# A block-scaled FFN and a low-rank expert layer on one core: rounding constant in one operation, weights' low halves by TensorE, a new order of the later batches

### What does this kernel compute?

```python
def cond(r, f, w, u, temb):                    # one per layer, k = v = f
    tf = sigmoid(sum(temb))
    decay = exp(-exp(w)) * (0.5 + 0.5 * tf)
    ek = exp(min(f, 30)); ekv = ek * f
    nf, df = scan(a * decay + ekv), scan(b * decay + ek)
    nb, db = the same two scans, reversed
    euk = exp(min(u + f, 30))
    base = sigmoid(r) * (nf + nb - ekv + euk * f) / max(df + db - ek + euk, 1e-8)
    return base * (0.8 + 0.2 * tf)

def q(t):                                      # blocks of 32 along the last axis
    s = max(max_abs(t) / 448, 1e-30)
    return s * float8_e4m3fn(t / s)

y = cond(x, f, w0, u0, c)
h = silu(q(y) @ q(gate_w).T) * (q(y) @ q(up_w).T)       # 512 -> 2048
x = x + q(h) @ q(down_w).T                              # 2048 -> 512
y = cond(x, f, w1, u1, c)
x = x + sum over the top 2 of 8 experts of p_e * (y @ A_e @ B_e)     # rank 128
```

### What does the change do?

- The rounding constant is made by one ScalarE operation (absolute value times 2^20 - 1), always into a PSUM bank; the lower bound is applied by VectorE's two rounding operations as a maximum.
- A weight's low half: TensorE takes the high half, scaled, off the transposed tile in the same PSUM bank, and ScalarE evicts what is left. VectorE did this before.
- The conditioning: the two start values of the first layer are made by ScalarE, both exponentials are limited by one VectorE operation, GpSimd no longer limits one of them, the clamp is folded into another VectorE operation and a ScalarE Relu. A new table says at which step each piece runs; y has two buffers in turn.
- Batches 1 and 2 run tile by tile (all four quarters of a token tile after each other), batch 3 in two pairs of quarters. The down products use two accumulator banks (`ps_o[k % 2]`) instead of four, and the sum with x is taken after each group. y tiles of the next batch stand six h units ahead of their first use.
- The banks `ps_t` and `ps_m` are taken in turn by all transposes. `split` has three buffers instead of two. The expert layer's loop is written out.

```diff
+def step_order():
+    steps = [(0, q, i) for q in range(4) for i in range(4)]
+    for b in (1, 2):
+        steps += [(b, q, i) for i in range(4) for q in range(4)]
+    for pair in ((0, 1), (2, 3)):
+        steps += [(3, q, i) for i in range(4) for q in pair]
+    return steps
...
-        after = (0, 1, 1, 1, 1, 2, 3) if j == 0 else (0, 1, 1, 2, 3, 4, 4)
+    after = [(0, 1, 1, 2, 1, 1, 2, 2, 3), (0, 1, 1, 2, 3, 4, 5, 12, 13)] + [(0, 1, 1, 2, 2, 3, 4, 4, 5)] * 3
...
         def constant_of(u):
-            return rr[:, u % 2, :] if u < STARTS[1] else ps_t[:, :]
+            return ps_o[2 + u % 2][:, :]
+        def turn(task):
+            return ps_turn[TURN_OF[task] % 2]
...
             def round_constant(u):
                 act.wait_ge(s_qp, u + 1)
-                nc.scalar.activation(rc[:, u % 2, :], qp[:, u % 4, :], ACT.Abs, scale=0.9375 / DOWN20,
-                                     saturate=False).then_inc(s_rc, 1)
-                act.wait_ge(s_rc, u + 1)
-                if u >= STARTS[1]:
-                    act.wait_ge(s_nq, u)
-                elif u >= 2:
+                if u >= 2:
                     act.wait_ge(s_nq, u - 1)
-                nc.scalar.activation(constant_of(u), rc[:, u % 2, :], ACT.Relu, scale=1.125, bias=nleast[:, 0:1])\
-                    .then_inc(s_rr, 1)
+                nc.scalar.activation(constant_of(u), qp[:, u % 4, :], ACT.Abs, scale=1.0 / DOWN20 - 1.0).then_inc(s_rc, 1)
...
             def round_up(u):
                 v.scalar_tensor_tensor(out=q, in0=constant_of(u), scalar=LEAST, in1=q,
-                                       op0=ALU.add, op1=ALU.add).then_inc(s_qt, 1)
+                                       op0=ALU.max, op1=ALU.add).then_inc(s_qt, 1)
...
-            def weight_low(u):                                   # VectorE
-                dve.wait_ge(s_tw_hi, W_OF[unit[1:]] + 1)
-                v.scalar_tensor_tensor(out=weight_home(unit, 1), in0=ps_t[:, :].rearrange("p (k t) -> p k t", k=4),
-                                       scalar=-(2.0 ** KW), in1=weight_home(unit, 0),
-                                       op0=ALU.mult, op1=ALU.subtract).then_inc(s_tw_lo, 1)
+            def weight_rest(u):                                  # TensorE
+                pe.wait_ge(s_tw_hi, W_OF[unit[1:]] + 1)
+                t.matmul(turn(unit)[:, :].rearrange("p (k t) -> p k t", k=4), back16[:, :], weight_home(unit, 0),
+                         start=False, stop=True, skip_group_check=True).then_inc(s_tw_sub, 1)
+            def weight_low(u):                                   # ScalarE
+                act.wait_ge(s_tw_sub, W_OF[unit[1:]] + 1)
+                nc.scalar.activation(weight_home(unit, 1), turn(unit)[:, :].rearrange("p (k t) -> p k t", k=4), ACT.Copy,
+                                     scale=-(2.0 ** KW)).then_inc(s_tw_lo, 1)
...
             def cond_a1(layer, j, c, b, moe=False):
-                v.tensor_tensor(ini[:, 1:2], fwd_d[:, T - 1:T], g, ALU.mult).then_inc(s_cd, 1)
+                if moe:
+                    v.tensor_tensor(ini[:, 1:2], fwd_d[:, T - 1:T], gb[:, layer, c, bass.ds(b, 1)], ALU.mult)
...
+            def cond_ini(layer, j, c, b, which):                 # ScalarE, first layer
+                nc.scalar.activation(ini[:, which:which + 1], fwd[:, T - 1:T], ACT.Copy,
+                                     scale=gb[:, layer, c, b:b + 1]).then_inc(s_ini, 1)
...
-                v.tensor_scalar(e, fwd_d[:, :], 1e-8, None, ALU.max).then_inc(s_cd, 1)
...
             def down(g):
-                split_product(ps_o[i][:, :], lambda a, k: hT[i][:, a, k, :], lambda c, k: wd[:, q, c, k, :],
-                              4, q == 0, q == NQ - 1, s_down)
+                if g == GROUPS[k][2] and k >= 2:
+                    pe.wait_ge(s_x1, k - 1)
+                split_product(ps_o[k % 2][:, :], lambda a, n: hT[g % 4][:, a, n, :], lambda c, n: wd[:, q, c, n, :],
+                              4, g == GROUPS[k][2], g == GROUPS[k][3], s_down)
...
-            with dve.Fori(1, NB - 1) as b:
+            for b in range(1, NB - 1):
                 experts(b, True)
```

More of the change, by code:

```diff
@@ L18, with group_order @@
 EVICT = 3
-BACK = 4
+LEAD = 6
 def weight_units(q):
     return [("w", m, q, r) for m in range(3) for r in range(4)]
-def unit_order():
+def step_order():
[5 more added lines that the diff above has]
+    return steps
+def group_order(steps):
+    groups = []
+    for n, (b, q, i) in enumerate(steps):
+        if b == 0 or not groups or groups[-1][:2] != (b, i):
+            groups.append((b, i, n, n))
+        else:
+            groups[-1] = groups[-1][:3] + (n,)
+    return groups
@@ L28, in unit_order @@
+def unit_order(steps):
     first = weight_units(0)
     units = first[:10] + [("y", 0, 0), first[10], ("y", 0, 1), first[11], ("y", 0, 2), ("y", 0, 3)]
[L30 to L48, removed]
+    begins, homes = [], []
+    for n, (b, q, i) in enumerate(steps):
+        for nb in range(1, 4):
+            for tile in range(4):
+                if n == max(steps.index((nb, 0, tile)) - LEAD, 13 + tile if nb == 1 else 0):
+                    units.append(("y", nb, tile))
+        if n % 16 == 0:
+            begins.append(len(units))
+        homes.append(len(units))
+        units.append(("h", b, q, i))
+        if b == 0 and q < 3:
+            units += weight_units(q + 1)[3 * i:3 * i + 3]
@@ L49, in conditioner_steps @@
+    return units, begins, homes
+STAGES = ("f", "x", "ft", "th", "a1", "a2", "a3", "ln", "b")
+def conditioner_steps(begins):
+    starts = [(0, 2, 4, 6), [begins[0] + 1 + 11 * c for c in range(4)]]
+    starts += [[begins[b] - 8 + 4 * c for c in range(4)] for b in range(1, 4)]
+    after = [(0, 1, 1, 2, 1, 1, 2, 2, 3), (0, 1, 1, 2, 3, 4, 5, 12, 13)] + [(0, 1, 1, 2, 2, 3, 4, 4, 5)] * 3
     plan = {stage: {} for stage in STAGES}
-    for j, chunks in enumerate(begins):
-        after = (0, 1, 1, 1, 1, 2, 3) if j == 0 else (0, 1, 1, 2, 3, 4, 4)
+    for j, chunks in enumerate(starts):
@@ L52, in conditioner_steps, with product_steps @@
         for c, step in enumerate(chunks):
-            for stage, lag in zip(STAGES, after):
+            for stage, lag in zip(STAGES, after[j]):
+                if j == 1 and c == 3 and lag == 12:
+                    lag = 6
                 plan[stage][step + lag] = (j, c)
     return plan
[L58 to L62, removed]
+def product_steps(units, homes, begins):
+    gates, ups, downs, sums = {}, {}, {}, {}
+    for n, u in enumerate(homes):
@@ L74, in adaln_ffn @@
+        wide = n < 12
+        down = u + (7 if wide else 4)
+        while down in downs:
+            down += 1
+        downs[down] = n
+    return gates, ups, downs
 def adaln_ffn(nc, x, f, cond, w0, u0, gate_w, up_w, down_w, w1, u1, router_w, moe_a, moe_b, out):
@@ L92, in adaln_ffn, with transposed @@
     KCW = 14
-    UNITS, STARTS = unit_order()
+    STEPS = step_order()
+    GROUPS = group_order(STEPS)
+    UNITS, BEGINS, HOMES = unit_order(STEPS)
     NU = len(UNITS)
-    LASTS = STARTS[-1]
-    COND = conditioner_steps(STARTS)
-    GATES, UPS = product_steps(UNITS)
+    LASTS = BEGINS[-1]
+    COND = conditioner_steps(BEGINS)
+    GATES, UPS, DOWNS = product_steps(UNITS, HOMES, BEGINS)
+    N_OF = {("h",) + step: n for n, step in enumerate(STEPS)}
+    GROUP_OF = {n: k for k, (_, _, a, z) in enumerate(GROUPS) for n in range(a, z + 1)}
+    LAST_OF = {(b, i): k for k, (b, i, _, _) in enumerate(GROUPS)}
+    SUMS = {u + 1: GROUP_OF[n] for u, n in DOWNS.items() if GROUPS[GROUP_OF[n]][3] == n}
+    def transposed():
+        order = []
+        for u in range(NU + HALF):
+            if HALF <= u and UNITS[u - HALF][0] == "w":
+                order.append(UNITS[u - HALF])
+            if u in COND["f"]:
+                order.append(("f",) + COND["f"][u])
+            if u in COND["x"]:
+                order.append(("x",) + COND["x"][u])
+            if u + 1 < NU and UNITS[u + 1][0] == "y":
+                order.append(UNITS[u + 1])
+        return order
+    TURNED = transposed()
+    TURN_OF = {task: k for k, task in enumerate(TURNED)}
     W_OF = {unit[1:]: n for n, unit in enumerate(unit for unit in UNITS if unit[0] == "w")}
@@ L233, in adaln_ffn @@
         s_xnat = sem("s_xnat")
-        s_xres = sem("s_xres")
-        s_x1out = sem("s_x1out")
+        s_xres = [sem(f"s_xres{i}") for i in range(4)]
+        s_x1out = [sem(f"s_x1out{i}") for i in range(4)]
+        s_xmoe = sem("s_xmoe")
         s_ftr = sem("s_ftr")
@@ L375, in _ @@
                 load_weight(u, UNITS[u])
-            load_residual(0, 0, x_t, None, 0)
+            for i in range(NT):
+                load_residual(0, i)
             sp.wait_ge(s_const, 7)
             sp.dma_start(rw[:, :, 0:NE], router_v).then_inc(s_rwl, 16)
-            for u in range(NU):
+            KEEPS = {}
+            for u, k in SUMS.items():
+                b, i, _, n = GROUPS[k]
+                if LAST_OF[b, i] == k:
+                    KEEPS[u + 1] = (b, i)
```

(101 more changed lines are left out.)

400 lines of the change are left out of this document (183 added, 217 removed).

### What does the profiler show before the change?

How to read it: one execution, slowest core, us unless ns; L and a number is a source line. 1 busy time by engine, 2 the same in 40 slices (tenths; PEclk the granted TensorE clock), 3 DMA queues, 4 the chain that set the end, 5 groups by cost and what they waited for, 6 DMA issues and landing times.

```text
span 1191.9 us, 11754 instructions
## 1 busy us (share of the span) xinstructions
PE 869.2 (73%) x3720; PEld 392.1 (33%) x3720; DVE 920.2 (77%) x1359; ACT 551.7 (46%) x827; POOL 655.9 (55%) x493
## 2 busy tenths in 40 slices
PE   1214364746648778999699997899977886886887
PEld 1112222322323334444344443444323232232333
DVE  6997989898876788886887868888689679589431
ACT  5445545463553545536544464444544343442411
POOL 4556757575655755666556665667625336244211
PEclk9999777877868889999899998999988888888889
DMA  5121212111112112341122311223451011010010
GB/s 168 35 82 47 57 47 59 45 53 45 45 55 87 36 30 69 71 106 45 26 71 71 105 43 31 71 71 81 108 174 71 1 71 71 1 70 0 0 71 35
DMA packets 111768, 72.29 MB, mean 61 GB/s; under 512 B 88544, under 2 KB 92640, under 8 KB 110176
## 3 DMA queue, kind: packets, MB, share of 16 engines
q1 hardware_dynamic: 111712, 71.61, 21.0%
HBM read 42.23 MB, written 8.39 MB: 42 GB/s over the span
## 4 chain that ended last, share of the span: by engine, by line
PE 36%; DVE 24%; issue 16%; POOL 15%; ACT 7%; DMA 1%; DVEq 0%; SPq 0%; POOLq 0%; ACTq 0%
PE ps_gate L1143 10%; PE ps_up L1143 10%; PE ps_o L1143 9%; POOL qp L461 5%; POOL split L472 4%; POOL qp L467 3%; PE ps_o L1282 3%; DVE fwd_d L814 2%; DVE amax L925 2%; DVE qp L900 2%; DVE wg L865 1%; DVE qp L906 1%; DVE src L917 1%; PE ps_t L1150 1%; POOL ekv L479 1%
## 5 line engine op out<-in xcount | busy, mean ns | idle before, releaser
L461 POOL TENSOR_TENSOR qp<-src,rinv 128x512 f32<-128x512 f32 x128 | 183.9, 1437 | 140.0 <-DVE rinv L938 140.0
L467 POOL TENSOR_TENSOR qp<-qp,scale 128x512 f32<-128x512 f32 x128 | 135.4, 1058 | 183.8 <-DVE qp L906 182.5
L1143 PE MATMUL ps_gate<-wg,yT 128*128 128x512 f16 x768 | 204.4, 423 | 21.1 <-ACT silu L613 17.6
L1143 PE MATMUL ps_up<-wu,yT 128*128 128x512 f16 x768 | 182.8, 389 | 0.4 <-DVE src L917 0.4
L1150 PE MATMUL ps_t<-ident,qp 128*128 128x128 f32 x192 | 43.4, 368 | 181.1 <-POOL qp L467 143.8
L472 POOL TENSOR_TENSOR split<-qp,split 128x512 f16<-128x512 f32 x80 | 127.6, 1596 | 2.3 <-ACT split L591 2.3
L1143 PEld LDWEIGHTS ps_gate<-wg,yT 128*128 128x128 f16 x768 | 81.6, 107 | 126.4 <-issue 38.6
L925 DVE TENSOR_REDUCE amax<-src 128x16 f32<-128x512 f32 x128 | 87.3, 682 | 44.8 <-ACT src L620 42.6
L1143 PEld LDWEIGHTS ps_up<-wu,yT 128*128 128x128 f16 x768 | 77.2, 101 | 91.3 <-issue 9.9
L498 POOL TENSOR_TENSOR wd<-qp,wd 128x512 f16<-128x512 f32 x32 | 43.5, 1362 | 115.2 <-ACT wd L672 115.2
L597 ACT ACTIVATE rc<-qp 128x512 fp8e5<-128x512 f32 x128 | 80.1, 626 | 43.8 <-POOL qp L461 43.0
(11 more groups left out here) (168 smaller groups left out, 1608.9 us busy)
## 6 DMA issues: line engine op xcount, KB each, us to landing
f_nat<-in_fside_BxSxS_dram SPq DMA_DIRECT2D x8, 1024.0 KB, 6.0
src<-in_L_ffn_gate_w_dram SPq DMA_DIRECT2D x16, 256.0 KB, 2.6
x_nat<-in_x_dram SPq DMA_DIRECT2D x4, 1024.0 KB, 8.7
x_res<-in_x_dram SPq DMA_DIRECT2D x4, 1024.0 KB, 6.0
src<-in_L_ffn_up_w_dram SPq DMA_DIRECT2D x16, 256.0 KB, 2.6
src<-in_L_ffn_down_w_dram SPq DMA_DIRECT2D x16, 256.0 KB, 3.0
x_dram<-x_res SPq DMA_DIRECT2D x4, 1024.0 KB, 4.2
x_nat<-x_dram SPq DMA_DIRECT2D x4, 1024.0 KB, 7.4
```

The source lines that it names most:

```text
L461: nc.gpsimd.tensor_tensor(blocks(qp[:, u % 4, :]), blocks(src[:, u % 4, :]), spread(rinv[:, u % 4, :]), ALU.mult).then_inc(s_qp, 1)
L467: nc.gpsimd.tensor_tensor(at, at, spread(scale[:, u % 4, :]), ALU.mult).then_inc(s_deq, 1)
L1143: ins = t.matmul(bank_, lhs(a, k), rhs(c, k), start=first and k == 0 and n == 0, stop=last and k == nk - 1 and n == 2)
```

### How long did it take before?

| what | value |
|---|---|
| time, median of 3 | 1191.8 us (1191.02 to 1192.14) |
| the profiled execution's own time | 1193.73 us |
| its span | 1191.9 us |
| busy: TensorE matmul, VectorE, ScalarE, GpSimd | 73%, 77%, 46%, 55% |
| VectorE, one first-layer conditioning chunk (20 of them): two 128x1 products for the scans' start values, L816 and L828 | 698 and 614 ns |
| the same: clamp of the denominator from below, L842; limit of one exponential, L858 | 716 and 531 ns |
| ScalarE: constant in fp8 (L597, x128), then in f32 to SBUF (L604, x72) | 626 and 722 ns |
| GpSimd: normalise (L461, x128), multiply back (L467, x128), low half (L472, x80) | 1437, 1058, 1596 ns |

### What was predicted before the run?

The prediction took VectorE to bound the kernel until about 400 us, and TensorE with some idle time to set batches 1 to 3. It summed 1192 - 65 - 25 - 8 = 1094 us, between 1058 and 1140.

### Did it help?

New time over old: 0.9368, so faster.

| | before | after |
|---|---|---|
| time, median | 1191.97 us (1191.02 to 1193.73, 4 runs) | 1116.21 us (1115.10 to 1119.99, 4 runs) |
| ratio | | 0.9368, 95% interval 0.9344 to 0.9393 |
| profiled execution, its span | 1193.73, 1191.9 us | 1115.99, 1114.3 us |
| busy: TensorE, VectorE, ScalarE, GpSimd | 73, 77, 46, 55% | 77, 77, 50, 52% |
| granted clock of TensorE, mean | 0.895 | 0.929 |

The change made the kernel 75.8 us faster (6.3%). The forecast was 1094 us, between 1058 and 1140.

A forecast was written before the change was run, and what follows sets the result against it.

The forecast's parts named there:

- Until about 400 us VectorE bounds the kernel, and 83 us less work there gives 65 us: Up to about 400 us: VectorE, busy 54.5 of 60 us, loses 83 us of work; 65 us counted as gain.
- The low halves leave VectorE, 33 us: Stage until about 400 us: 48 operations of 685 ns leave VectorE, 33 us of its 83 us less work.
- the longer path of a weight: Stage until about 400 us: TensorE, ScalarE, TensorE, ScalarE for a weight will show, so 65 us counted of 83.
- The rounding constant in PSUM, 38 us: Stage until about 400 us: two rounding operations fall from 1033 and 875 to about 690 ns, about 38 us for 72 units.
- Batches 1 to 3, 25 us: Batches 1 to 3: tile-by-tile order with y six units ahead closes two thirds of TensorE's idle time, 8 us a batch.
- The expert layer, 8 us: Expert layer: order kept; written-out loop, fewer VectorE operations and GpSimd's dropped limit give perhaps 8 us.
- The strongest other side, 4 us of every weight's longer path on the chain: Two TensorE-ScalarE round trips for each of 48 weights: 190 us, half hidden, about 1195 us; chance of slower 0.05.

### Why was the prediction right, and where its steps missed?

The main cause of the measured 75.8 us is work taken off VectorE in the weights' stage, the stretch from the first tile of h to the first of batch 1, which got 69.9 us shorter. With the three largest pieces of that work put back (the weights' low halves, the scans' start values, and the rounding constants in SBUF, which needed one of the three split buffers) the kernel took 1164.9 us instead of 1116.2, 48.7 us more, and the stage 40.2 more. Most of what is left of the stage's gain is the order: with short lags for the conditioning's pieces and the down products, and VectorE's work unchanged, the kernel took 1139.3 us, 23.1 more, and the stage 20.9 more. If the two add up, which no run tested, they make 61 of the 69.9 us. The remaining 9, among them one ScalarE operation less for each constant and GpSimd's dropped limit, were not tried alone.

The steps of the prediction:

- *Until about 400 us VectorE bounds the kernel, and 83 us less work there gives 65 us.* The size fits: the first h tile of batch 1 starts at 365.6 us instead of 431.7, 66 us earlier. That it fits so well is partly luck. VectorE's work up to that tile fell by 57.5 us and not by 83: by 45.8 in the weights' stage, and by 11.7 in the head before it (101.2 to 89.5), where it gave nothing, as the head grew by 3.8 us. Rounding (136.0 to 92.2 us), low halves (32.8 to 0) and start values (14.8 to 0) fell about as forecast or by more. But the scans rose from 54.1 to 67.0 us, the conditioning's other VectorE operations from 50.4 to 64.1, and the sums with x, 13 instead of 2 by then, from 1.3 to 8.2. Against that stood the wider lags of the conditioning's pieces and the down products, worth 20.9 us in the stage, which the prediction didn't price at all.
- *The low halves leave VectorE, 33 us.* As work, yes. As time, 6.9 us: with them on VectorE again the kernel took 1123.1 us. They went to ScalarE, which also makes the rounding constant, and with them there VectorE waited 16.6 us for that constant in the stage instead of 1.8. The prediction named the longer path of a weight as a loss, and the head shows it: 119.3 us before, 123.1 after, 119.1 with the low halves on VectorE again.
- *The rounding constant in PSUM, 38 us.* The largest piece. With every second constant in SBUF the kernel took 1139.65 us, 23.4 more, the same instruction 1075 and 818 ns from SBUF and 667 and 680 from PSUM.
- *Batches 1 to 3, 25 us.* Measured 19.0 us (10.3, 5.3 and 3.4 in batches 1, 2 and 3). In batches 1 and 2 together TensorE's idle time fell from 28.0 to 17.1 us. The prediction put most of that idle time down to the next batch's y tiles. In the trace before, 5.3 us of it were waits for y itself (3.2 and 2.1) and 10.4 were waits of the next transposes until ScalarE had taken a y tile out of the one bank that they shared:

```profile
PE ps_gate L1143 <- ACT silu L613: 11.9, 4, 4.1
PE ps_m L1150 <- ACT src L620: 10.4, 4, 4.5
PE ps_m L1150 <- DVE y_ch L870: 3.2, 2, 1.6
PE ps_gate L1143 <- DMA yT<-split: 2.1, 2, 1.5
```

After the change the last three are gone, and 10.1 us of waits for `silu` remain. Both the y tiles ahead of their use and the two transpose banks taken in turn would do that; neither was tried alone. Why 19 and not 25 stays open.

- *The expert layer, 8 us.* This step failed: it became 7.5 us longer. The prediction took its order as unchanged and did not look at the border. There the last tile's two down products now stood ahead of the router and the first expert product in TensorE's queue, and the last sum with x ahead of the router in VectorE's, where it waited 13.8 us. With the sum and its two down products behind the router, and the load for expert batch 1 ahead of the last store of x, the kernel took 1105.9 us, 10.3 less. From the logits of expert batch 1 on (943.0 to 1191.9 us before, 870.1 to 1114.3 after) the layer did get faster, 248.9 to 244.2 us, 4.7 us.
- *The strongest other side, 4 us of every weight's longer path on the chain.* It did not come: 48 times 4 us would be 190 us. In the stage after, TensorE's largest waits for ScalarE's evictions of weights are 4.5, 4.5, 4.0, 3.2 and 2.6 us in total by line, 18.8 together, and VectorE has 24.3 us of idle time in all.

What VectorE pays in SBUF is a meeting with GpSimd. With every second constant in SBUF, 67 of the 128 rounding operations that read it started with no GpSimd operation running and took 627 to 693 ns, as from PSUM; the 61 that started beside one took 928 to 1689 ns, and each ended 0.54 to 0.55 us after GpSimd's. In the kernel before, the product of one element in each partition, L816, shows the same. VectorE, then GpSimd:

```profile
886.72 1.04 DVE L816 TENSOR_TENSOR ini<-fwd_d,gb 128x1 f32<-128x1 f32 x1
...
903.50 0.16 DVE L816 TENSOR_TENSOR ini<-fwd_d,gb 128x1 f32<-128x1 f32 x1
```

```profile
885.51 2.23 POOL L479 TENSOR_TENSOR ekv<-wg,wu 128x512 f32<-128x512 f32 x1 [2.62 <-DVE wg L858]
...
901.46 1.81 POOL L488 TENSOR_SCALAR src<-src 128x512 f32<-128x512 f32 x1
```

It takes 0.16 us where GpSimd's operation has ended (901.46 + 1.81 = 903.27), and 1.04 us where one runs: it ends at 887.76, GpSimd's at 887.74. The Trainium skill, page "SBUF — State Buffer", section "SBUF: two separate sides", says that a VectorE operation with two SBUF inputs and a GpSimd operation that reads SBUF exclude each other for a whole instruction, whoever starts first; these rows agree. The same page, section "Who interferes with whom", says that an operation with at most one SBUF input (outside the two-port modes) doesn't take part; the 667 and 680 ns of rounding with the constant in PSUM agree.

### What carries over to other kernels?

Where VectorE bounds and GpSimd runs beside it, look first at VectorE operations with two SBUF inputs: with one of them in PSUM the rounding got 0.14 to 0.41 us shorter here in the mean, and for every second unit that was worth 23.4 us, against 6.9 us for moving 33 us of other work to ScalarE. Work moved off the bounding engine is worth its duration only where the engine that takes it doesn't make something else that the bounding one waits for; here 33 us moved gave 7. When an order is changed, read each engine's queue at the stage's border: one sum of 0.7 us and the two down products that it needs stood ahead of the next stage's first steps here, and putting them behind, together with one load moved ahead, gave 10 us.

### What did the runs show of the hardware?

- Small VectorE operations can be dear beside GpSimd. In the kernel before, all 17 of the 128x1 products L828 that started while a GpSimd operation ran ended with it (14 to 22 ns after) and took 933 to 1237 ns; the 15 others took 126 to 135 ns. In the kernel after, the 128x16 scale operation, whose only SBUF input is a tensor of 128x16, took 0.53 us from 758.50, to 759.03, and GpSimd's multiplication ran from 757.95 to 759.00. Of its 128 calls the 44 that started with no GpSimd operation running took 157 to 175 ns; of the 84 others each ended 28 to 117 ns after GpSimd's, so such a wait doesn't need two SBUF inputs. Whether this is the exception for the two-port modes was not tested. The reciprocal of 128x16 elements took 236 to 254 ns, beside GpSimd or not.
- ScalarE makes the two start values in 290 and 293 ns, where VectorE's means over all 32 calls were 698 and 614.
- Where the constant lies mattered also in the batches that TensorE bounds: with every second one in SBUF batches 1 to 3 grew by 2.2, 3.9 and 1.7 us.
